# Scatters and gathers in turn in the second stage of a graph-network kernel: GpSimd's order of issue

## The edit

In each step of the second stage the waits are taken first, and then scatter g and gather g are issued in turn for g = 0 to 3. The waits and their counts, the transfers and their number stay. The first stage's code is put in two helpers with the same order of issue.

```diff
-            def scatter(ch, dest, c, i, off):
-                k, s = at(i, off)
+            def may_scatter(ch, i, off):
+                k = at(i, off)[0]
                 sm = chain[ch]
                 pool.wait_ge(sm["pay"], k + 1)
                 if not isinstance(k, int) or k > 0:
                     pool.wait_ge(sm["scatter"], 16 * G * k)
                     pool.sem_inc(sm["landed"], 1)
-                for g in range(tiles(k)):
-                    nc.gpsimd.indirect_dma_start(
-                        dest[:, :], bass.IndirectOffsetOnAxis(ap=target[c][off % 4][:, g:g + 1], axis=0),
-                        pay[c][off % 4][:, g * F:(g + 1) * F], None, compute_op=ALU.add).then_inc(sm["scatter"], 16)
+
+            def scatter_tile(ch, dest, c, off, g):
+                nc.gpsimd.indirect_dma_start(
+                    dest[:, :], bass.IndirectOffsetOnAxis(ap=target[c][off % 4][:, g:g + 1], axis=0),
+                    pay[c][off % 4][:, g * F:(g + 1) * F], None, compute_op=ALU.add).then_inc(chain[ch]["scatter"], 16)
+
+            def scatter(ch, dest, c, i, off):
+                may_scatter(ch, i, off)
+                for g in range(tiles(at(i, off)[0])):
+                    scatter_tile(ch, dest, c, off, g)
...
-            def gather(i, off):
-                k, s = at(i, off)
-                for g in range(tiles(k)):
-                    n = TAIL if is_tail(k) and g == TF else P
-                    nc.gpsimd.indirect_dma_start(
-                        xg[off % 4][0:n, g * ROW:(g + 1) * ROW], None, table[:, :],
-                        bass.IndirectOffsetOnAxis(ap=gidx[off % 4][0:n, g:g + 1], axis=0)).then_inc(got[off % 4], 16)
+            def gather_tile(k, off, g):
+                n = TAIL if is_tail(k) and g == TF else P
+                nc.gpsimd.indirect_dma_start(
+                    xg[off % 4][0:n, g * ROW:(g + 1) * ROW], None, table[:, :],
+                    bass.IndirectOffsetOnAxis(ap=gidx[off % 4][0:n, g:g + 1], axis=0)).then_inc(got[off % 4], 16)
 
             def edges_step(i, off):
-                k = at(i, off)[0]
+                k, old = at(i, off)[0], at(i, off - LAG)[0]
                 if exists(k):
                     pool.wait_ge(S["gidx"], k + 1)
 
                     if not isinstance(k, int) or k >= 4:
                         pool.wait_ge(S["res"], quads_before(k - 4) + 1)
-                if exists(at(i, off - LAG)[0]):
-                    scatter(2, acc, 0, i, off - LAG)
-                if exists(k):
-                    gather(i, off)
+                if exists(old):
+                    may_scatter(2, i, off - LAG)
+                for g in range(G):
+                    if exists(old) and g < tiles(old):
+                        scatter_tile(2, acc, 0, off - LAG, g)
+                    if exists(k) and g < tiles(k):
+                        gather_tile(k, off, g)
```

## The program it belongs to

```python
def _L0_gnn_ref(x_node, x_edge, edge_index, W1, b1, W2, b2):
    agg = zeros.at[edge_index[0]].add(x_edge)
    agg = agg.at[edge_index[1]].add(x_edge)
    h = relu(concatenate([x_node, agg], axis=1) @ W1 + b1)
    return h @ W2 + b2

def _L1_gnn_ref(x, phi_r_cut, idx_i, idx_j, pair_mask, Wq, Wk, Wv):
    q, k, v = (einsum('nhf,hfg->nhg', x.reshape(n, 4, 16), W) for W in (Wq, Wk, Wv))
    alpha = (q[idx_j] * k[idx_j]).sum(-1) / 4 * (pair_mask * phi_r_cut)[:, None]
    return segment_sum(alpha[:, :, None] * v[idx_j], idx_i, n).reshape(n, f)

x = layernorm(x + _L0_gnn_ref(x, edge_attr_64, stack([src, dst]), W1, b1, W2, b2))
x = layernorm(x + _L1_gnn_ref(x, edge_weight, src, dst, edge_weight_n2, Wq, Wk, Wv))
```

## The kernel as it stood

| | us |
|---|---|
| median of 3 runs | 3200.16 |
| lowest, highest | 3188.36, 3205.89 |
| profiled execution, its own time | 3196.71 |
| profiled execution, span of the trace | 3194.6 |
| POOL busy in the span | 2403.8 (75%) |
| DVE busy | 1693.2 (53%) |
| PE busy | 1568.0 (49%) |
| ACT busy | 932.3 (29%) |

### Profiler output for the unedited kernel

One profiled execution on the slowest core, in us unless ns is written; L12 is line 12 of the kernel. 1 busy time (PEld: TensorE's weight loads), 2 busy tenths in 40 slices (PEclk: granted clock), 3 DMA queues, 4 the chain that ended last, 5 costly groups with the idle time before them and its releaser, 6 DMA issues. The chain is left out here.

```text
span 3194.6 us, 49652 instructions
## 1 busy us (share of the span) xinstructions
PE 1568.0 (49%) x14858; PEld 1255.2 (39%) x14858; DVE 1693.2 (53%) x5071; ACT 932.3 (29%) x2650; POOL 2403.8 (75%) x1623
## 2 busy tenths in 40 slices
PE   0033333333333333333307787888878887878200
PEld 0033333333333333333305565566656665556100
DVE  0155555455545554555415666666666666666765
ACT  0022112111211121121103444444444444444322
POOL 0058888888888888888887888888888888887644
PEclk9655555555555555555557989888888888899655
DMA  9986556656566556656635556666666666666699
GB/s 280 282 223 149 113 110 127 123 110 125 113 122 125 110 113 130 118 110 116 113 44 163 154 154 156 159 160 169 172 173 174 171 170 172 172 170 164 208 354 330
DMA packets 505501, 511.28 MB, mean 160 GB/s; under 512 B 190243, under 2 KB 406451, under 8 KB 492967
## 3 DMA queue, kind: packets, MB, share of 16 engines
q1 hardware_dynamic: 309576, 395.40, 38.1%
q0 software_dynamic: 187680, 89.74, 25.4%
q10 hardware_dynamic: 8210, 25.75, 2.0%
HBM read 267.74 MB, written 242.99 MB: 160 GB/s over the span
## 5 line engine op out<-in xcount | busy, mean ns | idle before, releaser
L457 POOL DMA_INDIRECT table<-pays,targets x391 | 635.5, 1625 | 305.8 <-DMA table<-zeros 186.9
L457 POOL DMA_INDIRECT acc<-pays,targets x391 | 649.4, 1661 | 137.0 <-issue 127.5
L457 POOL DMA_INDIRECT table<-payd,targetd x391 | 607.9, 1555 | 119.2 <-issue 102.1
L482 POOL DMA_INDIRECT edge_rows<-table,gidx x391 | 402.2, 1029 | 126.3 <-issue 107.0
L735 PE MATMUL pair<-ident,cols 128*128 128x128 f32 x391 | 108.9, 434 | 592.3 <-ACT cols L544 592.3
L798 PE MATMUL pair<-xaT,w 128*128 128x512 f32 x588 | 368.1, 713 | 0.7 <-ACT xaT L596 0.7
L744 PE MATMUL pair<-parts,samed 128*128 128x64 bf16 x2928 | 169.3, 238 | 398.1 <-DVE samed L931 398.0
L808 PE MATMUL pair<-w2c,hT 128*128 128x64 f32 x2350 | 338.4, 294 | 1.9 <-ACT hT L604 1.8
L808 PEld LDWEIGHTS pair<-w2c,hT 128*128 128x128 f32 x2350 | 332.0, 218 | 3.8 <-ACT hT L604 2.7
L744 PEld LDWEIGHTS pair<-parts,samed 128*128 128x128 bf16 x2928 | 154.1, 128 | 412.9 <-DVE samed L931 412.9
L735 PEld LDWEIGHTS pair<-ident,cols 128*128 128x128 f32 x391 | 70.0, 218 | 607.3 <-ACT cols L544 488.2
(11 more groups left out here) (109 smaller groups left out, 2997.8 us busy)
## 6 DMA issues: line engine op xcount, KB each, us to landing
node_rows<-table SPq DMA_DIRECT2D x97, 1024.0 KB, 5.3
table<-zeros SPq DMA_DIRECT2D x4, 12672.0 KB, 69.0
table<-node_out SPq DMA_DIRECT2D x97, 512.0 KB
same_kept<-sames SPq DMA_DIRECT2D x97, 320.0 KB, 4.4
sames<-same_kept SPq DMA_DIRECT2D x97, 320.0 KB, 5.7
acc<-zeros SPq DMA_DIRECT2D x22, 1152.0 KB
node_out<-in_x SPq DMA_DIRECT2D x97, 256.0 KB
node_rows<-acc SPq DMA_DIRECT2D x36, 512.0 KB, 5.2
```

The source lines that it names most:

```text
L457: nc.gpsimd.indirect_dma_start(dest[:, :], bass.IndirectOffsetOnAxis(ap=target[c][off % 4][:, g:g + 1], axis=0), pay[c][off % 4][:, g * F: ...
L482: nc.gpsimd.indirect_dma_start(xg[off % 4][0:n, g * ROW:(g + 1) * ROW], None, table[:, :], bass.IndirectOffsetOnAxis(ap=gidx[off % 4][0:n, ...
```

## Timing with the edit

Slower: a run takes 1.7% more time than it did.

The changed kernel takes 3252.78 us in the median (3250.66 to 3260.81), the kernel before 3199.80 us beside it: 53.0 us more, a ratio of 1.0174 with a 95% interval of 1.0141 to 1.0208. The profiled execution took 3253.72 us, its span is 3251.5 us.

A forecast was written before the change was run, and what follows sets the result against it. The prediction took GpSimd's queue of indirect DMAs to set the second stage's pace. It summed 3200 + 129 (stall for landings) + 26 (changes of kind) = 3355 us, range 3260 to 3470.

The forecast's parts named there:

- The queue sets the pace, and a landing that four gathers hid is no longer hidden by one.: Second stage, GpSimd's indirect-DMA queue: the wait for a step's last scatter to land has about 1.6 us cover, before 5.43.
- A stall of 1.4 us a step, 129 us in all.: Before a step's first scatter: idle gaps of 4.74, 2.89, 2.34 us less 1.6, over 92 steps; bounds 64 and 285.
- Changes of kind lengthen issues by 20 to 35 us.: GpSimd's issues in a second-stage step: three more changes of kind each way, 0.06 us each, add 0.2 to 0.4 us.
- The gathers' later landing is harmless.: Second stage: gathers landing later should cost nothing, being fetched steps ahead of GpSimd's next need of their results.
- The way to the other side, landings within 1.6 us and shorter issues.: Second stage: no stall, issues shrink from 1.62 to 1.55 us, 0.4 us a step won, 3163 us; faster by over 0.5%: 0.08.

## Review

### Why the change cost 53 us where 155 were forecast

The main cause is the wait for the landing of the scatters. GpSimd's queue of indirect DMAs sets the pace of the second stage, and before a step's first scatter it waits until the last scatter of the step before has landed. Issuing the two kinds in turn leaves one gather instead of four between them. The queue's idle time before scatters rose from 137.0 to 218.0 us, by 81 us, and the trace puts 106.9 of the 218.0 us, in 91 steps, down to landings. With two gathers behind the last scatter and six of the eight changes of kind kept, the time was that of the kernel before (ratio 0.9992, 0.9974 to 1.0010); with the scatters and the gathers each kept in a run of four but one gather behind the last scatter, the loss came back (1.0140); with none behind it, the kernel took 3348.5 us (1.0492). So what costs is the landing left without cover, and hardly the change of kind (some 10 us, see below).

Point by point:

- *The queue sets the pace, and a landing that four gathers hid is no longer hidden by one.* Right: the step's difference times 92 gives the measured difference to within 6 us in the changed kernel and in the four other variants tried.
- *A stall of 1.4 us a step, 129 us in all.* The mechanism was right, but this term of the sum failed in its size: a step gained 1.17 - 0.30 = 0.87 us, 81 us in all. From the end of the last scatter's issue to the next step's start pass 0.30 + 0.98 + 1.17 = 2.45 us, where the forecast's 1.4 us meant a landing of 3.0. It was read from gaps of 4.74, 2.89 and 2.34 us at the stage's end, where scatters stand alone, and drawn up by the largest; the shortest came nearest. The Trainium skill, in "DMA: Bandwidth & Descriptors" under "Anatomy of one DMA — SWDGE (gpsimd) path", puts a transfer from GpSimd's queue at about 2.0 us plus its bytes over 436 GB/s, most of it waiting for the confirmed write. For a scatter of 32 KB that makes an estimate of 2.1 us. The trace agrees if one counts from the end of the issue: 2.45 us, less the 0.30 us that stands between any two issues, is 2.15.
- *Changes of kind lengthen issues by 20 to 35 us.* This step failed too, and in sign: the issues got shorter by 31 us. Changes of kind do cost a little. Undelayed, eight issues taken in turn need 4 x 1.59 + 4 x 0.985 = 10.30 us and two runs of four 10.19 us, which makes 10 us in 92 steps. But the forecast left out a larger term. In the kernel before the second scatter took 1.94 us in the mean against 1.57 undelayed, and the second gather 1.23 against 0.99, because they often started while VectorE ran an operation with two SBUF inputs. In the changed order the step's phases fell so that only the third gather met one (1.15 against 0.98). With 0.02 us at the third scatter the delays come to 0.37 + 0.24 + 0.02 = 0.63 us a step before, and to 0.17 after: 92 x 0.46 = 42 us given back. With VectorE's addition of each node's two sums replaced, in the kernel before, by a one-input operation of the same size, the second scatter took 1.57 us and the kernel 3152.7 us where the kernel before took 3193.4 beside it (ratio 0.9875).
- *The gathers' later landing is harmless.* Right: the idle time before gathers was 126.3 us before and is 126.4 us after.
- *The way to the other side, landings within 1.6 us and shorter issues.* Half of it came, and for another reason than the one given: a scatter behind a gather shrank only from 1.62 to 1.59 us, the rest of the shrinking came from the operations of VectorE, and the landings, at 2.45 us, did not fit.

The sum that the rows support is 81 - 31 = 50 us, against 53 measured.

### What to carry to other kernels

Where a queue must wait for its own last transfer to land, count the time of the issues that stand between, and order them so that it exceeds the landing: here 2.45 us, so two gathers (2.9 us with the gaps) are enough and one (1.6 us) is not. A queue that never idles can still lose time inside its issues: compare the shortest and the mean duration of the same instruction by its place in the step, and look at what VectorE runs at the start of the long ones. A reordering moves all phases, so such delays come and go with it, and a forecast that sums only the intended effect misses them.

### What the runs showed of the hardware

An indirect DMA's issue on GpSimd that starts while VectorE runs an operation with two SBUF inputs ends later by the rest of that operation, less 0.12 us: 2.03 us instead of 1.57 in one step, up to 0.5 us each, 56 us over 1180 us of the second stage before. One that starts first is not delayed (1.57 us), and a reduction of the same size (0.68 us, one input) delays nothing (1.57 us). The Trainium skill's "SBUF — State Buffer", under "Who interferes with whom", says that a VectorE instruction with two SBUF inputs contends with a GpSimd instruction that reads SBUF, as the second input comes through an interface that both share, and that `tensor_reduce` never does on this chip. The traces agree, with issues of indirect DMAs as the instruction that waits. That it is the read of the row indices that waits is likely, but no run here isolates it.
